# Node update of a graph layer with a routed FFN: router logits from the unnormalised row, softmax division split over two engines

## Chip, cores, metric

One core of a Trainium2 chip runs the whole kernel in one launch. The metric is the device time of that launch in microseconds, lower is better. PE is the matmul engine (its weight loads have a track of their own, PEld), DVE the vector engine, ACT the scalar engine, POOL GpSimd, SP the engine that issues most DMAs.

## What is computed

The input is 6250 nodes of 512 features and 100000 edges sorted by target. Cut to what matters here:

```
x1  = x + rst / max(denom, 1e-16)          # rst, denom: sums over a node's edges, 8 heads of 64 features
ln  = (x1 - mean(x1)) / sqrt(var(x1) + eps)
logits = ln @ Wr + br                      # 8 experts
e   = argmax(logits)                       # top 1, its gate is softmax over one value, so 1
y   = x1 + relu(ln @ W1[e] + b1[e]) @ W2[e] + b2[e]
```

## The kernel before, in words

Five phases, each a block of its own in which every engine has its own program, with a barrier between blocks. `prepare_phase` normalises and projects all nodes, `message_phase` gathers rows for 784 tiles of 128 edges and leaves per node 512 message sums and 8 denominators in the DRAM tensor `sums`. Both are untouched.

`node_update_phase` (L931) walks over NT = 49 tiles of 128 nodes. `tiles` unrolls the first 8 tiles, loops over passes of 8 (the PE program: passes of 4), and unrolls the rest. Per tile:

- SP: `load` brings the tile of `sums` (L967, `agg`, 260 KB) and of `x` (L968, `xt`, 256 KB) into rings of 8, five tiles ahead; `store` (L972) writes `row`, which is x1 and two more columns, to `x1_rows` in DRAM (257 KB) once `xn` is ready. The router's weights `wr` (L961) and bias `brb` (L962) are loaded first.
- DVE: `denominator` (L997, L998) makes 1/max(denom, 1e-16) for one tile, three tiles ahead; `add_mean` adds x and the averaged messages (L1005), takes statistics (L1007) and writes mean and variance into the row's two extra columns (L1009, after a one-element instruction, L110); `normalise` overwrites the variance by its inverse root (L1014) and writes the normalised tile `xn` (L1016); `keep_routes` (L1021) adds the bias to the logits and keeps them in `c.route`.
- ACT: `average` multiplies the 8 heads by their inverse denominators, one instruction a head (L1051), three tiles ahead; `root` takes the square root of the variance (L1057); `copy` brings the transposed tile from PSUM to SBUF (L1062).
- PE: `transpose` turns the four 128x128 pieces of `xn` (L1087); `route` multiplies them by `wr` (L1094), four matmuls with 8 moving columns each, recorded as eight weight loads. The order is transpose(i+1), route(i).
- POOL does nothing in this phase.

`route_phase` (L1108) then assigns each node a slot in the list of its expert. SP meanwhile loads all FFN weights (L1150 to L1154). `ffn_phase` (L1252) takes 56 tiles of listed nodes: POOL gathers rows of `x1_rows` (L1282), DVE normalises with the mean and inverse root from the row's two extra columns (L1304), PE transposes (L1372), multiplies (L1379), transposes (L1387), multiplies (L1394), ACT copies (L1349) and applies relu (L1354), DVE adds biases and residual (L1310, L1316, L1317), POOL scatters (L1289).

Of the kernel before, what the change touches and what calls it, by code (L numbers as in the profile page):

```python
# [13 lines left out]
P = 128  # L14
N = 6250
E = 100000
D = 512
# [913 lines left out]
def node_update_phase(nc, c, x, sums, x1_rows, Wr, br):  # L931

    R = 8
    with ExitStack() as ctx:
        sb, ps, sem = tensors(nc, ctx, "upd")
        wr = sb("wr", [P, KC, NX])
        brb = sb("brb", [P, NX])
        agg = sb("agg", [P, R, SUM])
        xt = sb("xt", [P, R, D])
        den = sb("den", [P, 2, H])  # L940
        rst = sb("rst", [P, 2, D])
        stats = sb("stats", [P, 2, 6])
        std = sb("std", [P, 2, 1])
        row = sb("row", [P, 4, XROW])
        xn = sb("xn", [P, 2, D])
        xT = sb("xT", [P, 2, D])
        ps_t = [ps(f"t{i}", [P, D]) for i in range(2)]
        ps_r = [ps(f"r{i}", [P, NX]) for i in range(2)]
        weights_in = sem("weights_in")
        tile_in = [sem(f"tile_in{i}") for i in range(R)]  # L950
        row_out = [sem(f"row_out{i}") for i in range(4)]
        den_ready, averaged = sem("den_ready"), sem("averaged")
        added, moments, std_ready, xn_ready = sem("added"), sem("moments"), sem("std_ready"), sem("xn_ready")
        transposed, copied, routed, routes_read, ordered = (sem("transposed"), sem("copied"), sem("routed"),
                                                            sem("routes_read"), sem("ordered"))
        exists = below(NT)
# [3 lines left out]
        def _(sp):  # L960
            sp.dma_start(wr[:, :, :], Wr.rearrange("(k p) n -> p k n", p=P)).then_inc(weights_in, 16)  # L961
            sp.dma_start(brb[:, :], br.rearrange("(o n) -> o n", o=1).broadcast_to([P, NX])).then_inc(weights_in, 16)  # L962

# [6 lines left out]
            def store(i, r):  # L970
                sp.wait_ge(xn_ready, i + 1)
                sp.dma_start(x1_rows[bass.ds(i * P, P), :], row[:, r]).then_inc(row_out[r], 16)  # L972

            def step(i, r, k):
                if exists(i + 5):
                    load(i + 5, (r + 5) % R)
                if not isinstance(i, int) or i > 0:
                    store(i - 1, (r + 3) % 4)

            for i in range(5):  # L980
                load(i, i)
            tiles(sp, None, NT, R, step)
            store(NT - 1, (NT - 1) % 4)
            for r in range(4):
                sp.wait_ge(row_out[r], 16 * -(-(NT - r) // 4))

        @block.vector
        def _(dve):
            link = Chain(dve, ordered)
            dve.wait_ge(weights_in, 32)  # L990

            def denominator(i, r, k):

                s = r % 2
                dve.wait_ge(tile_in[r], 32 * (k + 1))
# [519 lines left out]
```

## Time and profile before

| | before |
|---|---|
| median of 3 runs | 1751.94 us (1750.99 to 1752.94) |
| the profiled execution: its time | 1752.64 us |
| its span, first to last instruction | 1750.5 us |
| busy share of the span: PE, PEld, DVE, ACT, POOL | 85%, 69%, 73%, 30%, 55% |
| mean granted TensorE clock | 0.901 |

The node update takes about 148 of the 1750.5 us (from 1311 to 1459). In the page's picture of the span in 40 slices these are four slices in which PE, DVE and ACT are all busy for nine tenths, the granted clock is 0.5, and the DMA engines are at nine tenths too. The update ends with a barrier and everything later starts from it, so a microsecond gained there is gained at the end unless something later gives it back. Busy shares over the span say nothing of this phase; the views below are of it alone.

### The profile page before, as it was taken

What the parts mean: (1) busy time and instruction counts of PE and PEld (TensorE: products, weight loads), DVE (VectorE), ACT (ScalarE), POOL (GpSimd) and SP (SyncE); (2) the same over time, 40 slices, a digit from 0 to 9 for tenths busy, and PEclk for the clock granted to TensorE, in tenths of its full rate; (3) what the DMA queues carried; (4) which work ended last, traced back from release to release, by engine and by line L of the source; (5) the groups of instructions that cost most, each with busy time, mean ns of one, the idle gap of its engine ahead of it and who ended that gap; (6) DMA issues with size and microseconds to landing.
All of it is one profiled execution on the core that took longest, in us unless ns stands there. A gap on an engine that the chain in (4) does not pass through costs nothing. (4 is left out here: it accounts for less than half of the span.)

```text
span 1750.5 us, 40495 instructions
## 1 busy us (share of the span) xinstructions
PE 1479.8 (85%) x8584; PEld 1204.4 (69%) x8585; DVE 1282.4 (73%) x3469; ACT 531.9 (30%) x2033; POOL 964.4 (55%) x1093
## 2 busy tenths in 40 slices
PE   4999939888888888888898888988787994799996
PEld 3888827667676767766677667777666993566664
DVE  5756568878878878877888768888758998455553
ACT  1321112222222222223222323332219991122221
POOL 2300047777777777777777777777730003444442
PEclk9999969999999899999899989999995555899998
DMA  5444458878888888888888888888849987433331
GB/s 190 143 133 133 130 173 236 237 236 243 242 252 242 243 247 248 248 239 269 249 247 254 254 249 259 267 259 254 255 135 302 284 269 270 134 124 120 121 117 41
DMA packets 136685, 374.16 MB, mean 214 GB/s; under 512 B 23344, under 2 KB 27442, under 8 KB 136204
## 3 DMA queue, kind: packets, MB, share of 16 engines
q0 software_dynamic: 75968, 250.03, 48.8%
q1 hardware_dynamic: 52316, 93.79, 16.3%
q10 hardware_dynamic: 8208, 28.58, 4.9%
q14 instruction: 171, 1.40, 0.2%
q8 instruction: 22, 0.36, 0.1%
HBM read 320.29 MB, written 54.70 MB: 214 GB/s over the span
## 5 line engine op out<-in xcount | busy, mean ns | idle before, releaser
L584 POOL DMA_INDIRECT msg_rows<-node_table,msg_index x832 | 794.2, 955 | 237.8 <-issue 225.9
L855 PE MATMUL msg_ps_sum<-msg_message,msg_hot 128*128 128x260 f32 x3328 | 841.9, 408 | 28.8 <-DVE msg_message L643 23.6
L855 PEld LDWEIGHTS msg_ps_sum<-msg_message,msg_hot 128*128 128x128 f32 x3328 | 650.0, 201 | 135.7 <-issue 33.1
L643 DVE TENSOR_TENSOR msg_message<-msg_rows,msg_ps_chain 128x2048 f32<-128x2048 f32 x208 | 473.4, 2276 | 0.0
L757 ACT COPY msg_stage<-logit 128x48 bf16 x832 | 190.6, 231 | 175.0 <-issue 102.9
L840 PEld LDWEIGHTS msg_ps_chain<-msg_stage,msg_hotT 128*128 128x128 bf16 x2496 | 87.1, 96 | 174.5 <-issue 138.1
L840 PE MATMUL msg_ps_chain<-msg_stage,msg_hotT 128*128 128x16 bf16 x2496 | 93.5, 170 | 124.3 <-ACT msg_stage L757 116.0
L625 DVE TENSOR_SCALAR msg_hot<-lane,step_dst 128x128 f32<-128x128 f32 x832 | 187.3, 297 | 0.0
L455 PE MATMUL prp_ps_v<-proj,prp_xT 128*128 128x264 f32 x784 | 184.6, 389 | 0.0
L763 ACT ACTIVATE msg_ps_chain<-msg_z 128x32 f32<-128x32 f32 x208 | 41.8, 201 | 447.3 <-DVE msg_z L637 327.2
L455 PEld LDWEIGHTS prp_ps_v<-proj,prp_xT 128*128 128x128 f32 x784 | 146.7, 192 | 23.1
L634 DVE TENSOR_TENSOR msg_z<-msg_rows,msg_ps_chain 128x32 f32<-128x32 f32 x208 | 38.2, 183 | 121.4 <-issue 89.7
L1289 POOL DMA_INDIRECT out<-ffn_yo,nodes x56 | 56.7, 1013 | 119.4 <-DVE ffn_yo L1317 119.4
L1161 POOL TENSOR_SCALAR rou_place<-lane,rou_row_of 128x128 bf16<-128x128 f32 x14 | 15.6, 1133 | 183.9 <-DVE rou_row_of L1204 183.9
L1379 PE MATMUL ffn_ps_h<-w,ffn_xT 128*128 x448 | 108.2, 385 | 4.0 <-ACT ffn_xT L1349 3.4
L1394 PE MATMUL ffn_ps_y<-w,ffn_hT 128*128 x224 | 105.4, 593 | 0.6 <-ACT ffn_hT L1354 0.6
L1051 ACT ACTIVATE upd_rst<-upd_agg,upd_den 128x64 f32<-128x64 f32 x392 | 98.8, 337 | 8.8 <-DVE upd_den L998 8.8
L1316 DVE TENSOR_TENSOR ffn_yo<-ffn_ps_y,b2b 128x512 f32<-128x512 f32 x56 | 38.7, 692 | 74.4 <-PE ffn_ps_y L1394 74.4
L1379 PEld LDWEIGHTS ffn_ps_h<-w,ffn_xT 128*128 128x128 f32 x448 | 81.8, 193 | 14.6 <-issue 5.4
L1094 PEld LDWEIGHTS upd_ps_r<-upd_wr,upd_xT 128*128 128x128 f32 x392 | 89.5, 333 | 0.0
L575 POOL MEMSET msg_junk<- 1x9 f32 x1 | 0.1, 98 | 157.8 <-POOLq L125 157.8
L1094 PE MATMUL upd_ps_r<-upd_wr,upd_xT 128*128 128x8 f32 x392 | 83.9, 344 | 0.0
(188 smaller groups left out, 1310.9 us busy)
## 6 DMA issues: line engine op xcount, KB each, us to landing
msg_dst_wide<-dst_rows ACTq DMA_DIRECT2D x52, 512.0 KB
msg_rows<-node_table,msg_index POOLq DMA_INDIRECT x832, 3.9
node_table<-prp_row SPq DMA_DIRECT2D x49, 260.0 KB, 2.1
sums<-msg_out SPq DMA_DIRECT2D x49, 260.0 KB, 4.1
upd_agg<-sums SPq DMA_DIRECT2D x49, 260.0 KB, 3.7
x_rows<-upd_row SPq DMA_DIRECT2D x49, 257.0 KB, 3.9
prp_xt<-in_x SPq DMA_DIRECT2D x48, 256.0 KB, 2.8
upd_xt<-in_x SPq DMA_DIRECT2D x48, 256.0 KB, 4.5
```

Source lines behind the costliest of these rows:

```text
L455: ins = pe.matmul(ps_v[s][:, half, 0:PROJ // 2], xT[:, s, k * P:(k + 1) * P], w.proj[:, k, half * (PROJ // 2):(half + 1) * (PROJ // 2)], s ...
L584: pool.indirect_dma_start(out=rows[:, r, j], out_offset=None, in_=table, in_offset=bass.IndirectOffsetOnAxis(ap=index[:, r, j:j + 1], axis ...
L625: ins = dve.tensor_scalar(hot[:, q, j], c.lane[:, :], c.step_dst[:, bass.ds(g * G + j, 1)], None, ALU.is_equal)
L643: dve.tensor_tensor(message[:, b, :, 0:D].rearrange("p g (h f) -> p g h f", h=H), rows[:, q, :, 0:D].rearrange("p g (h f) -> p g h f", h=H ...
L757: ins = act.copy(stage[:, b, j].rearrange("p a l -> p (a l)"), c.logit3[:, bass.ds(at, 6 * H)])
L840: ins = pe.matmul(ps_er[e][:, j], hotT[:, e, j], stage[:, b, j, part], start=part == 0, stop=part == 2)
L855: ins = pe.matmul(ps_sum[:, half * BANK:][:, bass.ds(at, SUM // 2)], hot[:, q, j], message[:, q % 2, j, half * (SUM // 2):(half + 1) * (SU ...
L1051: ins = act.activation(rst[:, s, h * HD:(h + 1) * HD], agg[:, r, h * HD:(h + 1) * HD], ACT.Identity, scale=den[:, s, h:h + 1])
L1094: ins = pe.matmul(ps_r[s][:, :], xT[:, s, k * P:(k + 1) * P], wr[:, k], start=k == 0, stop=k == KC - 1)
L1289: pool.indirect_dma_start(out=y, out_offset=bass.IndirectOffsetOnAxis(ap=c.nodes[:, t:t + 1], axis=0), in_=yo[:, t % 2], in_offset=None, b ...
L1379: ins = pe.matmul(ps_h[:, s], xT[:, s, k * P:(k + 1) * P], f.w1[:, k, bass.ds(e * HID, HID)], start=k == 0, stop=k == KC - 1)
L1394: ins = pe.matmul(ps_y[s][:, :], hT[:, s, k * P:(k + 1) * P], f.w2[:, k, bass.ds(e * D, D)], start=k == 0, stop=k == HC - 1)
```

## The change

The router's product is now taken of x1 itself. With s = the column sums of Wr, ln @ Wr + br = (x1 @ Wr - mean * s) * rstd + br, and this is done for many tiles at once on DVE (`normalise_routes`): tiles 0 to 39 in the middle of step 44, tiles 40 to 48 at the end. The column sums come from four matmuls of ones against `wr` ahead of the first transpose. `xn`, the per-tile root and the per-tile inverse are gone from this phase. `x1_rows` now holds the variance, and the FFN phase takes root (ACT) and inverse (DVE) for each of its tiles. Heads 0 to 3 are divided on ACT, heads 4 to 7 on POOL in one instruction with a broadcast operand; POOL also copies mean and variance aside. Denominators are made for two tiles at once, four tiles ahead. SP loads six tiles ahead, stores after `moments`, and loads `wr` third and `brb` last. PE's order is transpose(i), route(i-1), in passes of 8. The core of the diff:

```
 def node_update_phase(...):
+    A = 4
+    ON_ACT = 4
+    EARLY = NT // R * R - R
...
             def store(i, r):
-                sp.wait_ge(xn_ready, i + 1)
+                sp.wait_ge(moments, i + 1)
...
             def step(i, r, k):
-                if exists(i + 5):
-                    load(i + 5, (r + 5) % R)
+                if exists(i + 6):
+                    load(i + 6, (r + 6) % R)
                 if not isinstance(i, int) or i > 0:
                     store(i - 1, (r + 3) % A)
-            for i in range(5):
+            for i in range(2):
                 load(i, i)
+            sp.dma_start(wr[:, :, :], ...).then_inc(weights_in, 16)
+            for i in range(2, 6):
+                load(i, i)
+            sp.dma_start(brb[:, :], ...).then_inc(weights_in, 16)
...
+            def denominators(i, r, k, n):
+                for a in range(n):
+                    dve.wait_ge(tile_in[r + a], 32 * (k + 1))
+                wait(dve, averaged, i + n - R)
+                wait(dve, scaled, i + n - R)
+                link(dve.tensor_scalar(den[:, r:r + n], agg[:, r:r + n, D:SUM], 1e-16, None, ALU.max))
+                dve.reciprocal(den[:, r:r + n], den[:, r:r + n]).then_inc(den_ready, n)
             def add_mean(i, r, turn):
                 dve.wait_ge(averaged, i + 1)
+                dve.wait_ge(scaled, i + 1)
+                wait(dve, row_out[s], 16 * turn)
+                wait(dve, transposed, i - A + 1)
+                wait(dve, moments_kept, i - A + 1)
...
-            def normalise(i, r):
-                dve.wait_ge(std_ready, i + 1)
-                link(dve.reciprocal(row[:, r, D + 1:XROW], std[:, s]))
-                dve.tensor_scalar(xn[:, s], row[:, r, 0:D], row[:, r, D:D + 1], row[:, r, D + 1:XROW],
-                                  ALU.subtract, ALU.mult).then_inc(xn_ready, 1)
...
+            def normalise_routes(first, last, kept, turn):
+                n = last - first
+                dve.wait_ge(rooted, turn)
+                dve.wait_ge(routes_read, kept)
+                dve.reciprocal(rstd[:, first:last], rstd[:, first:last])
+                link(dve.tensor_tensor(shift[:, first:last], <mean, broadcast>, <columns, broadcast>, ALU.mult))
+                link(dve.tensor_tensor(routes, routes, shift[:, first:last], ALU.subtract))
+                link(dve.tensor_tensor(routes, routes, <rstd, broadcast>, ALU.mult))
+                link(dve.tensor_tensor(routes, routes, <brb, broadcast>, ALU.add))
+            denominators(0, 0, 0, 2)
+            denominators(2, 2, 0, 2)
             def step(i, r, k):
+                if r % 2 == 0 and exists(i + 4):
+                    denominators(i + 4, (r + 4) % R, k + (r + 4) // R, 2 if exists(i + 5) else 1)
+                add_mean(i, r, R // A * k + r // A)
+                if isinstance(i, int) and i == 1:
+                    dve.wait_ge(columns_summed, 1)
+                    dve.tensor_copy(columns[:, :], ps_columns[:, :])
+                if not isinstance(i, int) or i > 1:
+                    keep_routes(i - 2, r % 2)
+                if isinstance(i, int) and i == EARLY + 4:
+                    normalise_routes(0, EARLY, EARLY, 1)
...
+        @block.gpsimd
+            def scale(i, r):
+                pool.wait_ge(den_ready, i + 1)
+                wait(pool, added, i - A + 1)
+                pool.tensor_tensor(rst[:, s, at:D]..., agg[:, r, at:D]..., den[:, r, ON_ACT:H]<broadcast>, ALU.mult).then_inc(scaled, 1)
+            def keep_moments(i, s):
+                pool.wait_ge(moments, i + 1)
+                pool.tensor_copy(moved_mean[:, bass.ds(i, 1), :], row[:, s:s + 1, D:XROW]).then_inc(moments_kept, 1)
+            scale(0, 0)
+            scale(1, 1)
+            def step(i, r, k):
+                if exists(i + 2):
+                    scale(i + 2, (r + 2) % R)
+                keep_moments(i, r % A)
...
         @block.scalar
-                for h in range(H):
+                for h in range(ON_ACT):
...
-            def root(i, r): ...
+            def roots(first, last):
+                act.wait_ge(moments_kept, last)
+                act.activation(rstd[:, first:last], moved_mean[:, first:last, 1], ACT.Sqrt, ...)
...
+                if exists(i + 2):
+                    average(i + 2, (r + 2) % R)
+                if not isinstance(i, int) or i > 0:
+                    copy(i - 1, (r + 1) % 2)
+                if isinstance(i, int) and i == EARLY + 1:
+                    roots(0, EARLY)
...
             pe.wait_ge(weights_in, 32)
+            for k in range(KC):
+                ins = pe.matmul(ps_columns[:, :], c.ones[:, :], wr[:, k], start=k == 0, stop=k == KC - 1)
+            ins.then_inc(columns_summed, 1)
             def step(i, r, k):
-                if exists(i + 1):
-                    transpose(i + 1, (r + 1) % 2)
-                route(i, r % 2)
-            tiles(pe, None, NT, 4, step)
+                transpose(i, r % A)
+                if not isinstance(i, int) or i > 0:
+                    route(i - 1, (r + 1) % 2)
+            tiles(pe, None, NT, R, step)
+            route(NT - 1, (NT - 1) % 2)
 def ffn_phase(...):
             def normalise(t, r, turn):
+                dve.wait_ge(std_ready, t + 1)
                 dve.wait_ge(gathered[r], 16 * (turn + 1))
+                link(dve.reciprocal(std[:, r % 4], std[:, r % 4]))
...
         @block.scalar
+            def root(t, r, turn):
+                act.wait_ge(gathered[r], 16 * (turn + 1))
+                wait(act, xn_ready, t - 3)
+                act.activation(std[:, r % 4], rows[:, r, D + 1:XROW], ACT.Sqrt, ...).then_inc(std_ready, 1)
+            for t in range(3):
+                root(t, t, 0)
             copy(0, 0)
             copy(1, 1)
             def step(t, r, k):
                 relu(t, r % 2)
+                if exists(t + 3):
+                    root(t + 3, (r + 3) % R, k + (r + 3) // R)
```

## Rows read from the trace of the kernel before

**Rows 1.** Windows, middle of the update: busy us per engine, clock, DMA share, GB/s

```profile
1335.00:1437.00 102.00, 96.98 (x446) 93.51 (x445) 94.40 (x334) 99.74 (x371) 0.00 (x0) 0.50 0.96 288
```

**Rows 2.** Timeline, one tile of the update: start, duration, engine, line, operation

```profile
1374.23 2.02 ACT L1051 ACTIVATE upd_rst<-upd_agg,upd_den 128x64 f32<-128x64 f32 x8
1374.55 0.68 DVE L1005 TENSOR_TENSOR upd_row<-upd_xt,upd_rst 128x512 f32<-128x512 f32 x1
1374.69 0.71 PEld L1087 LDWEIGHTS upd_ps_t<-ident,upd_xn 128*128 128x128 f32 x4 [0.17 <-DVE upd_xn L1016]
...
1374.85 0.35 SPq L972 DMA_DIRECT2D x_rows<-upd_row  x1
...
1375.39 1.83 PEld L1094 LDWEIGHTS upd_ps_r<-upd_wr,upd_xT 128*128 128x128 f32 x8
...
1376.05 0.33 SPq L968 DMA_DIRECT2D upd_xt<-in_x  x1
...
1376.22 0.17 DVE L997 TENSOR_SCALAR upd_den<-upd_agg 128x8 f32<-128x8 f32 x1
...
1376.46 0.56 ACT L1062 COPY upd_xT<-upd_ps_t 128x512 f32<-128x512 f32 x1
1376.59 0.17 DVE L1014 RECIPROCAL upd_row<-upd_std 128x1 f32<-128x1 f32 x1
1376.79 0.55 DVE L1016 TENSOR_SCALAR upd_xn<-upd_row 128x512 f32<-128x512 f32 x1
...
1377.25 0.69 DVE L1005 TENSOR_TENSOR upd_row<-upd_xt,upd_rst 128x512 f32<-128x512 f32 x1
1377.39 0.71 PEld L1087 LDWEIGHTS upd_ps_t<-ident,upd_xn 128*128 128x128 f32 x4 [0.17 <-DVE upd_xn L1016]
```

**Rows 3.** Timeline: transposes of tiles 4 and 48, last routes, last logits kept

```profile
1333.28 0.71 PEld L1087 LDWEIGHTS upd_ps_t<-ident,upd_xn 128*128 128x128 f32 x4 [0.17 <-DVE upd_xn L1016]
...
1454.24 0.72 PEld L1087 LDWEIGHTS upd_ps_t<-ident,upd_xn 128*128 128x128 f32 x4 [0.18 <-DVE upd_xn L1016]
...
1454.94 3.54 PEld L1094 LDWEIGHTS upd_ps_r<-upd_wr,upd_xT 128*128 128x128 f32 x16
...
1458.61 0.17 DVE L1021 TENSOR_TENSOR route<-upd_ps_r,upd_brb 128x8 f32<-128x8 f32 x1 [1.54 <-PE upd_ps_r L1094]
```

**Rows 4.** Windows, the first loads of the update alone (columns as in rows 1)

```profile
1318.00:1322.00 4.00, 0.00 (x0) 0.00 (x0) 3.35 (x10) 3.97 (x14) 0.00 (x0) 0.50 1.05 405
```

**Rows 5.** DMA issues of x tiles from 1312 to 1320, then from 1330 to 1340: median us to landing

```profile
upd_xt<-in_x SPq DMA_DIRECT2D x7, 256.0 KB, 5.6
...
upd_xt<-in_x SPq DMA_DIRECT2D x4, 256.0 KB, 4.5
```

**Rows 6.** Timeline of SP: the update's first DMA, and its 14th

```profile
1310.98 0.40 SPq L961 DMA_DIRECT2D upd_wr<-in_L_ffn_Wr  x1
...
1317.57 0.45 SPq L968 DMA_DIRECT2D upd_xt<-in_x  x1
```

**Rows 7.** POOL arithmetic elsewhere: ns min/median/max, first and last start

```profile
L230 POOL TENSOR_TENSOR wlog<-wlog,attn x4: 1260/1261/1270, 15.7 to 19.3; 128x512 f32<-128x512 f32 x4
...
L1161 POOL TENSOR_SCALAR rou_place<-lane,rou_row_of x14: 613/1026/1591, 1471.8 to 1485.9; 128x128 bf16<-128x128 f32 x14
```

**Rows 8.** Route phase, a DVE operation of 392 columns on SBUF

```profile
1460.69 0.57 DVE L1176 TENSOR_TENSOR rou_score<-rou_score,rou_rank 128x392 f32<-128x392 f32 x1
```

**Rows 9.** The update's one table load on ACT: ns min/median/max

```profile
L1057 ACT ACT_TABLE_LOAD  x1: 1283/1283/1283, 1320.7 to 1320.7; - x1
```

**Rows 10.** Timeline, start of the FFN phase, and one wait of a later tile

```profile
1497.47 0.59 ACT L1349 COPY ffn_xT<-ffn_ps_x 128x512 f32<-128x512 f32 x1 [41.49 <-PE ffn_ps_x L1372]
...
1498.43 3.06 PEld L1379 LDWEIGHTS ffn_ps_h<-w,ffn_xT 128*128 128x128 f32 x8
...
1498.58 0.60 DVE L1304 TENSOR_SCALAR ffn_xn<-ffn_rows 128x512 f32<-128x512 f32 x1 [0.98 <-DMA ffn_rows<-x_rows,nodes]
...
1510.38 0.42 DVE L1310 TENSOR_TENSOR ffn_h<-ffn_ps_h,b1b 128x256 f32<-128x256 f32 x1 [0.50 <-PE ffn_ps_h L1379]
```

More of the change, by code:

```diff
@@ L1006, in add_mean @@
                 dve.wait_ge(added, i + 1)
[L1007 removed]
+                link(dve.bn_stats(stats[:, s % 2], row[:, s, 0:D]))
                 carry_wait(dve, c)
[L1009 to L1017 removed]
+                dve.bn_aggr(row[:, s, D:XROW], stats[:, s % 2]).then_inc(moments, 1)
@@ L1040, in _ @@
-            tiles(dve, link, NT, R, step)
-            keep_routes(NT - 1, (NT - 1) % 2)
+                dve.tensor_scalar(c.route[:, bass.ds(i * NX, NX)], ps_r[s][:, :], 1.0, None, ALU.mult).then_inc(routes_read, 1)
+            def normalise_routes(first, last, kept, turn):
+                n = last - first
+                routes = c.route[:, first * NX:last * NX].rearrange("p (t e) -> p t e", e=NX)
+                wide = [P, n, NX]
+                dve.wait_ge(rooted, turn)
+                dve.wait_ge(routes_read, kept)
+                dve.reciprocal(rstd[:, first:last], rstd[:, first:last])
+                link(dve.tensor_tensor(shift[:, first:last], moved_mean[:, first:last, 0].unsqueeze(2).broadcast_to(wide),
+                                       columns[:, :].unsqueeze(1).broadcast_to(wide), ALU.mult))
+                link(dve.tensor_tensor(routes, routes, shift[:, first:last], ALU.subtract))
+                link(dve.tensor_tensor(routes, routes, rstd[:, first:last].unsqueeze(2).broadcast_to(wide), ALU.mult))
+                link(dve.tensor_tensor(routes, routes, brb[:, :].unsqueeze(1).broadcast_to(wide), ALU.add))
@@ L1045, in average @@
             def average(i, r):
-                s = r % 2
                 act.wait_ge(den_ready, i + 1)
-                wait(act, added, i - 1)
-                for h in range(H):
-                    ins = act.activation(rst[:, s, h * HD:(h + 1) * HD], agg[:, r, h * HD:(h + 1) * HD], ACT.Identity,
-                                         scale=den[:, s, h:h + 1])
+                wait(act, added, i - A + 1)
+                for h in range(ON_ACT):
+                    ins = act.activation(rst[:, r % A, h * HD:(h + 1) * HD], agg[:, r, h * HD:(h + 1) * HD], ACT.Identity,
+                                         scale=den[:, r, h:h + 1])
                 ins.then_inc(averaged, 1)
-            def root(i, r):
-                act.wait_ge(moments, i + 1)
-                act.activation(std[:, r % 2], row[:, r, D + 1:XROW], ACT.Sqrt, bias=c.eps[:, 0:1]).then_inc(std_ready, 1)
+            def roots(first, last):
+                act.wait_ge(moments_kept, last)
+                act.activation(rstd[:, first:last], moved_mean[:, first:last, 1], ACT.Sqrt, bias=c.eps[:, 0:1]).then_inc(rooted, 1)
             def copy(i, s):
```

93 lines of the change are left out of this document (38 added, 55 removed).

## The prediction

> **What bounds the kernel now.** I read the page's 40 slices first, for where the update lies, then the windows of its middle. There PE, DVE and ACT are each busy for over nine tenths, ACT most of all: 99.74 of 102 us [rows 1]. Three engines near full mean that taking load off two moves the bound only as far as the third. The timeline of one tile says how far. From one transpose to the next is 1377.39 - 1374.69 = 2.70 us [rows 2]. ACT has no gap in it: 2.02 us of averages, a root, a copy. PE waits 0.17 us for DVE's `xn` in each tile, and DVE's `xn` waits for ACT's root. From tile 4 to tile 48 the mean is (1454.24 - 1333.28) / 44 = 2.749 us [rows 3]: 2.70 and some 0.05 for loop turns. The granted clock is 0.50, the lower of PE's two levels (1.2 GHz), all through [rows 1].
>
> **PE's own pace.** At this clock the transposes' loads take 1375.39 - 1374.69 = 0.70 us until the routes' loads begin [rows 2]. Sixteen route loads in a row took 3.54 us [rows 3], eight 1.83 [rows 2], so eight more cost 1.71. A PE that never waits needs 0.70 + 1.71 = 2.41 us a tile. The change leaves its matmuls per tile as they are.
>
> **DVE and ACT after it.** DVE turns in the same 2.70 us. Out go the inverse (1376.79 - 1376.59 = 0.20) and `xn` (1377.25 - 1376.79 = 0.46) [rows 2]; a denominator pair (1376.59 - 1376.22 = 0.37 a tile) is made once for two tiles, half of it saved: 2.70 - 0.20 - 0.46 - 0.18 = 1.86 us. ACT keeps half its averages and the copy: 1.0 + 0.56 = about 1.6. Neither bounds.
>
> **POOL.** Its new multiply has 256 columns. Nearest row: the same operation on 512 columns, 1.26 us [rows 7], so 0.63 by half. The other bound comes from `rou_place`, 128 columns in up to 1.591 us beside a busy DVE [rows 7], so up to 3.2 for 256. I take 0.63, since that row is the same operation and type; with a small copy POOL needs about 0.9 us a tile.
>
> That `rou_place` spreads from 613 to 1591 ns says that POOL can be held up while DVE works [rows 7]. The Trainium skill (SBUF — State Buffer, Who interferes with whom) says that a DVE operation with two SBUF inputs and a GpSimd operation that reads SBUF exclude each other for a whole instruction, and the first to start wins. By that rule DVE's add (0.69 us) would wait for POOL's 0.63 in the worst case, DVE would turn in 1.86 + 0.63 = 2.49 instead of 1.86, and the gain per tile would shrink by 0.08 us against PE's 2.41. I leave it out of the sum: the multiply starts just after `moments`, when DVE mostly waits for routes or for a landing anyway.
>
> **DMA and its delay.** A tile moves 260 + 256 + 257 KB = 792 thousand bytes. At 2.41 us that is 328 GB/s. The share of 0.96 at 288 GB/s [rows 1] looks full, but the first loads alone ran at 405 GB/s with share 1.05 [rows 4]: the share counts waiting, bandwidth is left. The delay matters more. The new order puts load(i+6) behind store(i-2), which waits for `moments` of i-2, and every second step DVE stands still until two tiles four and five ahead have landed. `moments` to the issue of the x load is one store and two loads, 1376.05 - 1374.85 = 1.20 us [rows 2]. Landing takes 4.5 us at today's rate and 5.6 when the queue is full [rows 5]; at 328 GB/s, on the line between 288 and 405, 4.5 + 1.1 * 40 / 117 = 4.9. Between the landing and the `moments` that frees the next but one pair lie two DVE turns, 3.72. So four tiles need at least 3.72 + 1.20 + 4.9 = 9.8, 2.45 a tile; 2.41 (PE) if landing takes 4.5, and 2.63 at 5.6. I take 2.45 and today's 0.05 for loop turns: **2.50**. From tile 4 to 48: 44 * (2.749 - 2.50) = **11.0 us gained**.
>
> **The start.** SP now issues 13 DMAs ahead of `brb`. Fourteen took 1317.57 + 0.45 - 1310.98 = 7.04 us, 0.50 each [rows 6], so `brb` goes out at 1317.5 and lands at 1322.0 to 1323.1 [rows 5]. PE then sums columns (8 loads, 1.83) and starts tile 0 at about 1324.4. DVE now waits for tiles 0 to 5 before its first add: x of tile 5 issued at 1317.0, landed by 1322.6, denominators 0.4, add 0.7: 1323.7, just ahead of PE. The table load (1.283 us [rows 9]), which now lies in the start, goes. The loads for tiles 8 and 9 wait for `moments` of tiles 0 and 1 (about 1326.3), so tile 4 is transposed at about 1333.5 against 1333.28 now [rows 3]: **0.2 lost**, between 1.5 won and 2 lost.
>
> **The middle and the end.** The early `normalise_routes` has one small and four operations of 320 columns. 392 columns take 0.57 [rows 8], 8 take 0.17 [rows 3], so 320 take 0.50: 0.2 + 4 * 0.53 = 2.3 us on DVE in step 44. Tile 45's add comes at 2.3 + 0.7 = 3.0 to 3.2 against the 2.41 that PE needs: **0.8 lost**. The Sqrt table load (1.283) and the root in ACT's step 41 fit: 1.6 + 1.6 = 3.2 us, and the copy that follows is wanted 3.1 us after its transpose starts. At the end four operations of 72 columns (0.24 and 0.03 each) and one small one follow the last logits: **1.2 lost**. The last two routes stay as they are.
>
> **The FFN phase.** ACT must take the roots of tiles 0 to 2 before its first copy, so that copy waits for the third gather (landed by 1498.5 [rows 10]): it starts at about 1498.7 and not at 1497.47, and the first product starts at about 1499.3 and not at 1498.43: **0.9 lost**. Later tiles: the inverse adds 0.20 on DVE ahead of an add that finds 0.50 us of idle time [rows 10]; roots go on ACT, idle most of the time. With 56 tiles, 0.05 us of leak each would be 3 us; I take nothing. No table is loaded between root and relu: the traced FFN phase, in which relu follows the update's Sqrt, has no table load.
>
> **Sum:** 11.0 - 0.2 - 0.8 - 1.2 - 0.9 = 7.9 us gained. The profiled execution took 1752.64 us (span 1750.5, 2.1 around it), 0.7 above the median of 1751.94. Against the median: 1751.94 - 7.9 = **1744.0 us**. About 0.2%, 3.5 us, can be told from no change.
>
> **Rivals.**
> - *The landings bind.* Two rows ahead of the pair are all that the loads have, where the old order gave more. At 5.6 us of delay the turn is 2.63, with loop turns 2.68: 44 * 0.07 = 3.0, less 3.1, so 1751.8: no change. For: the share of 0.96 and 5.6 in the start [rows 1, 5]. Against: the bandwidth of rows 4. Chance 0.20.
> - *POOL becomes the bound.* Price: the multiply at the median of `rou_place` per column, 2 * 1.026 = 2.05, and the copy with its waits up to 1.0, so 3.05 us a tile [rows 7]; 44 * (3.05 - 2.75) = 13 and 3.1 more: 1768. It decides from 2.75 us of POOL, or of DVE held by POOL, per tile. For: the spread of `rou_place`. Against: rows of the same operation at 1.26 for twice the columns. Chance 0.12.
> - *PE's clock rises* once its waits go. Then PE drops out and the landing loop (2.37 at 4.5 us) or DVE binds: 44 * 0.33 = 14.5, less 3.1: 1740.5. Against: PE is busy for 96.98 of 102 us already and still at 0.50 [rows 1]. Chance 0.08.
> - *Not what it says:* the taken-off work is paid again in the FFN, by 0.1 us in each of 56 tiles: 1749.6, still a little faster. Against: the 0.50 us of idle time [rows 10]. Chance 0.05.
> - The forecast itself, 1740 to 1748: 0.55.
>
> **Numbers.** Its own range is from a turn of 2.41 with 1.5 won at the start (1738.5) to one of 2.60 (1748.5). The range to hold 8 in 10 reaches from the clock case to the landing case with a bad start: 1738 to 1754; POOL as the bound is left out. Faster by over 0.2%: 0.55 + 0.08 + part of the FFN and landing cases = 0.67. Same: 0.20. Slower: 0.13.
>
> **What would show it.** Transposes 2.45 to 2.55 us apart, at clock 0.50; PE's idle time before the transposes gone, or owed to an add that came late because DVE's denominators waited for the landing of `xt`; POOL's multiply at 0.6 to 0.7 us; a first transpose near 1324; a gap of about 0.8 at tile 45; the update's end some 9 us earlier and the FFN phase as long as before but for its first tile. It is wrong if POOL's operations are over 2 us, if the granted clock leaves 0.50, or if the turn stays at 2.7.

## The result, and the profile after

The kernel after the change took **1754.32 us** (median of 20 executions, 1751.58 to 1757.66), the kernel before 1752.1 us beside it: ratio 1.0015, 95% interval 1.0009 to 1.0022. It is slower by 0.15%, within the 0.2% that was called no change, and above the range of 1738 to 1754. The forecast of 7.9 us gained did not come.

Because the message phase ahead of the update ends up to 7 us earlier or later in kernels that are identical up to there, positions in two traces can't be compared. Lengths of stages can. Each is counted from its own first event (us; before's profiled execution, then after's):

| stage | before | after | forecast |
|---|---|---|---|
| update: first DMA to tile 4's transposes | 22.30 | 21.91 | 0.2 longer |
| turn from one tile's transposes to the next, tiles 4 to 43 | 2.75 | 2.668 | 2.50 |
| turns 43 to 44, 44 to 45 | 2.70, 2.70 | 4.99, 4.28 | 2.5, 3.3 |
| last transposes to route phase | 4.82 | 6.43 | 6.0 |
| whole update | 148.08 | 148.84 | 8.8 shorter |
| FFN: first gather to first `h` | 10.01 | 11.28 | 0.9 longer |
| first to second `h` | 4.15 | 5.22 | same |
| second `h` to last `y` | 230.98 | 231.95 | same |

The update lost 0.8 us instead of gaining 8.8, and the FFN phase lost 3.3 instead of 0.9. The first is most of the miss. (The two stages together lost 4.1 us by these two traces; the medians are 2.2 apart, and the message phase ahead of them varies by more than that.) The windows of the update's middle in the kernel after (columns as in [rows 1], which they answer to):

```profile
1332.00:1434.00 102.00, 95.31 (x459) 94.43 (x459) 75.07 (x229) 60.42 (x194) 38.57 (x77) 0.50 0.94 290
```

ACT fell from 99.74 to 60.42 of 102 us, DVE from 94.40 to 75.07, POOL took 38.57. So the load came off. But PE, meant to become the bound without pause, is busy for 95.31: now nothing is full. The groups of instructions between 1310 and 1460 name what DVE waits for (busy us, mean ns | idle us before them, and what ended it):

```profile
L1127 PEld LDWEIGHTS upd_ps_t<-ident,upd_row 128*128 128x128 f32 x196 | 40.9, 246 | 12.4 <-DVE upd_row L1016 8.2 <-issue 4.0
L1069 POOL TENSOR_TENSOR upd_rst<-upd_agg,upd_den 128x256 f32<-128x256 f32 x49 | 37.2, 760 | 28.3 <-DVE upd_den L1006 27.0 <-issue 1.1
L1005 DVE TENSOR_SCALAR upd_den<-upd_agg 128x16 f32<-128x16 f32 (+1 forms) x25 | 5.7, 230 | 39.3 <-DMA upd_xt<-in_x 37.1 <-POOL upd_rst L1069 2.0
```

DVE's pair of denominators, one small instruction in two tiles, stands behind 37.1 us of waiting for the landing of x: 13 of these are the first landing, 5 more lie ahead of the first row, 19 in the turns behind it. The 2.0 us that the view puts down to POOL are landings too: in all three places x landed 0.1 us before DVE went on. POOL's multiply takes 0.76 us: it is no bound. One such wait in the timeline (start, length, instruction; in brackets the idle time before it and what ended it), and one round of what sets it:

```profile
1381.48 2.42 SPq L971 DMA_DIRECT2D upd_agg<-sums  x1
1384.09 0.33 SPq L972 DMA_DIRECT2D upd_xt<-in_x  x1
...
1388.70 0.17 DVE L1005 TENSOR_SCALAR upd_den<-upd_agg 128x16 f32<-128x16 f32 x1 [2.46 <-DMA upd_xt<-in_x]
...
1389.28 0.69 DVE L1016 TENSOR_TENSOR upd_row<-upd_xt,upd_rst 128x512 f32<-128x512 f32 x1
...
1390.02 0.71 PEld L1127 LDWEIGHTS upd_ps_t<-ident,upd_row 128*128 128x128 f32 x4 [1.73 <-DVE upd_row L1016]
...
1390.89 0.13 DVE L1024 TENSOR_SCALAR route<-upd_ps_r 128x8 f32 x1
...
1391.16 0.69 DVE L1016 TENSOR_TENSOR upd_row<-upd_xt,upd_rst 128x512 f32<-128x512 f32 x1
...
1393.04 0.36 SPq L976 DMA_DIRECT2D x_rows<-upd_row  x1
...
1394.25 0.33 SPq L972 DMA_DIRECT2D upd_xt<-in_x  x1
...
1398.37 0.18 DVE L1005 TENSOR_SCALAR upd_den<-upd_agg 128x16 f32<-128x16 f32 x1 [0.50 <-POOL upd_rst L1069]
```

Read it as a ring. The x load issued at 1384.09 lets DVE go on 4.61 us later, at 1388.70, and PE, starved for 1.73 us, transposes at 1390.02. From there to the store of the second tile DVE takes 1393.04 - 1388.70 = 4.34 us: 0.58 for the pair of denominators, twice 1.88 for the tiles. From that store to the next x load that a pair waits for SP takes 1.21, and the load has to land: this one after 4.0 us, 0.1 before its pair at 1398.37. The median of all x loads in the stretch is 4.7. One round for four tiles is thus about 4.34 + 1.21 + 4.7 = 10.25 us, **2.56 a tile**, already above PE's own 2.45.

The rounds themselves are longer. The 19 pairs between 1333 and 1431 show rounds from 9.7 to 12.4 us, 10.8 in the mean of eight that join up (from the pair at 1339.77 to that at 1425.97), which is 2.69 a tile. Added up over all 18 rounds in the loop, from the pair of tiles 8 and 9 on, the mean round of 10.78 is 4.46 of DVE, 1.22 of SP, 4.95 until the load lands and 0.15 until DVE starts. The x loads that stand in the ring are every second one, and they take 4.95 in the mean, more than the median of all; that, DVE's 4.46 and the 0.15 are the difference from 2.56. The longest round, 12.4, is the one with the 2.42 us DMA issue above; the shortest, 9.7, has a landing of 4.0. Late landings lengthen a round and early ones shorten it.

The stretch around tile 44 holds two more waits:

```profile
1429.06 0.32 SPq L972 DMA_DIRECT2D upd_xt<-in_x  x1
...
1437.85 0.17 DVE L1005 TENSOR_SCALAR upd_den<-upd_agg 128x8 f32<-128x8 f32 x1 [2.89 <-DMA upd_xt<-in_x]
...
1439.38 0.71 PEld L1127 LDWEIGHTS upd_ps_t<-ident,upd_row 128*128 128x128 f32 x4 [2.27 <-DVE upd_row L1016]
...
1442.92 0.69 DVE L1016 TENSOR_TENSOR upd_row<-upd_xt,upd_rst 128x512 f32<-128x512 f32 x1
1443.66 0.72 PEld L1127 LDWEIGHTS upd_ps_t<-ident,upd_row 128*128 128x128 f32 x4 [1.76 <-DVE upd_row L1016]
```

The first is the last tile of x, issued at 1429.06 and waited for until 8.8 us later. The second is the early `normalise_routes`, the forecast gap at tile 45.

### The profile page after: what moved, and what is told of

It is laid out like the page before. It is cut to its first block and busy times, and to the rows that moved or that the text cites. A ratio compares the mean times of both kernels' runs of the same rounds, so it can differ in the third digit from the quotient of the medians.

```text
span 1752.1 us, 40630 instructions
## 1 busy us (share of the span) xinstructions
PE 1472.1 (84%) x8592; PEld 1201.7 (69%) x8593; DVE 1265.2 (72%) x3390; ACT 480.6 (27%) x1846; POOL 1013.5 (58%) x1191
## 5 line engine op out<-in xcount | busy, mean ns | idle before, releaser
L455 PEld LDWEIGHTS prp_ps_v<-proj,prp_xT 128*128 128x128 f32 x784 | 147.4, 193 | 22.9
L618 DVE TENSOR_SCALAR msg_hotT<-msg_dst_wide,part 128x512 bf16<-128x512 bf16 x208 | 75.6, 365 | 0.1
L642 DVE TENSOR_SCALAR msg_message<-msg_ps_chain 128x32 f32<-128x32 f32 x208 | 38.9, 187 | 47.9 <-PE msg_ps_sum L855 45.0
```

Source lines behind the costliest of these rows:

```text
L455: ins = pe.matmul(ps_v[s][:, half, 0:PROJ // 2], xT[:, s, k * P:(k + 1) * P], w.proj[:, k, half * (PROJ // 2):(half + 1) * (PROJ // 2)], s ...
L618: dve.tensor_scalar(hotT[:, q % S].rearrange("p g n -> p (g n)"), dst_wide[:, q // WG % 2, q % WG], c.part[:, 0:1], None, ALU.is_equal).th ...
```

## The experiments

**Theory 1: the landing ring sets the turn.** Rivals: POOL's pass, or its quarrel with DVE over SBUF; the DMA engines' bandwidth; the reordered start and end alone. Each run below was timed against the kernel before on its own chip.

### Denominators two tiles ahead instead of four

```diff
-            denominators(2, 2, 0, 2)
-                if r % 2 == 0 and exists(i + 4):
-                    denominators(i + 4, ...)
+                if r % 2 == 0 and exists(i + 2):
+                    denominators(i + 2, ...)
```

> The changed kernel, but each pair of denominators is made two tiles ahead and not four, so DVE stands still only if a load issued six tiles ahead has not landed four tiles later. Theory (the loop from moments over store, load and landing to the denominators sets the turn, 2.67 us from tile 4 to 43): with two more turns of slack the waits of DVE for xt vanish and the turn falls to PE's own 2.46 us, so 39 tiles give 8 us; the wait of 2.5 us for the last x tile ahead of tile 44 goes too; update stage 138 us against 148.8, whole kernel near 1744. Rival (POOL's multiply holds DVE's port, or POOL is late): turn stays at 2.6 or more and only the last tile's wait goes, whole kernel near 1752. Rival (the DMA engines are full at share 0.95): turn stays near 2.65 and waits for xt stay.

Measured: 1743.81 us against 1752.22, ratio 0.9953 (0.9941 to 0.9966). The ring now spans six tiles: (4.34 + 1.2 + 4.9) / 6 = 1.74 us a tile, far under PE's pace: its x loads had landed 4.2 us, in the mean, before their pair was made. The windows of the middle:

```profile
1332.00:1434.00 102.00, 99.61 (x485) 99.16 (x485) 84.31 (x245) 62.47 (x202) 44.92 (x80) 0.50 0.92 295
```

PE is as good as full (99.61 of 102 us), the turn is 2.505, the update 138.8 us instead of 148.8, and DVE waits for x once after the first landing (2.4 us in all, against 24.0). It moves the same bytes at a higher rate, so bandwidth was not the bound. This alone gives back what the forecast had wanted, 1743.8 against 1744.0. That the two agree so closely is partly luck: the update is 9.3 us shorter than before, where 8.8 were forecast, and the FFN phase lost 3.2 in this profile, where 0.9 were.

### The FFN's order of roots and copies

```diff
-            for t in range(3):
-                root(t, t, 0)
+            root(0, 0, 0)
+            root(1, 1, 0)
             copy(0, 0)
+            root(2, 2, 0)
             copy(1, 1)
```

> The changed kernel, but in the FFN phase ACT copies tile 0 before it takes the root of tile 2. Theory (the first copy waits for the third gather and with that moves the start by 0.9 us and the rise of PE's clock by another 1.3): first product 0.6 to 0.9 us earlier after the first gather, FFN phase 1 to 2.3 us shorter than the changed kernel's. Rival (the FFN's extra 3.3 us come from the root and inverse in every tile): FFN phase shorter by under 0.5 us. Whole kernel 1752 to 1753.5 by the theory, 1754 by the rival.

Measured: 1755.34 us, ratio 1.0015 (1.0002 to 1.0027), no different from the change itself. The first `h` comes 10.95 us after the first gather instead of 11.28. Over all profiles it comes after 10.20 to 11.38 us with the old order (seven kernels, 11.0 in the mean) and after 9.75 to 10.95 with the new one (six kernels, 10.4), so the order may be worth half a microsecond, too little for the whole time to show. The second turn was 4.18 instead of 5.22, but it was so too in runs with the old order (4.14 in the run with the loads five ahead): that microsecond is when the clock rose in that execution, not the order of the copies. The update, which this edit does not touch, took 2.4 us more than in the profile of the change, with a turn of 2.700: so much a turn bound by landings varies by itself.

### Six heads on ACT, two on POOL

```diff
-    ON_ACT = 4
+    ON_ACT = 6
```

> The changed kernel, but POOL multiplies two heads (128 columns) and ACT six. Theory (landing loop): no change of the turn, 2.67, whole kernel within 1 us of the changed kernel. Rival (POOL's multiply costs DVE its port): the turn falls by up to 0.1 us a tile, 4 us over the update.

Measured: 1753.53 us, ratio 1.0011 (1.0001 to 1.0021); turn 2.660, where the unchanged update had 2.668 and 2.700. POOL in the middle of the update:

```profile
L1069 POOL TENSOR_TENSOR upd_rst<-upd_agg,upd_den 128x128 f32<-128x128 f32 x39 | 22.6, 581 | 1.3 <-issue 1.1
L1005 DVE TENSOR_SCALAR upd_den<-upd_agg 128x16 f32<-128x16 f32 x19 | 3.5, 183 | 17.0 <-DMA upd_xt<-in_x 16.6 <-POOL upd_rst L1069 0.4
```

POOL has less to do and the turn does not move; the waits for x stay. POOL is out as the bound.

### The FFN part alone, on the update of before

The kernel before with the inverse left out of the rows and taken in the FFN phase:

```diff
-                link(dve.reciprocal(row[:, r, D + 1:XROW], std[:, s]))
+                link(dve.reciprocal(std[:, s], std[:, s]))
...
+            for t in range(3):
+                root(t, t, 0)
```

> The kernel before, but its rows keep the variance and the FFN phase takes root and inverse as in the changed kernel; the update is otherwise as before. Theory: costs what the FFN phase lost in the changed kernel, 2 to 3.3 us (1754 to 1755.5), the update unchanged at 148 us. Rival (only the start of the FFN counts, and the rest was chance of where the clock rose): 0.9 to 1.2 us.

Measured: 1753.19 us, ratio 1.0006 (0.9997 to 1.0016): from 0.5 us gained to 2.8 lost, so no cost is shown by the times. Its trace has the first `h` 0.2 us later and 0.6 us more over the remaining tiles, 0.9 in the whole phase. In the profiles of the thirteen kernels with this part the FFN phase took from 245.63 to 248.45 us, 246.9 in the mean, against 245.14 in the one profile before. The longest was the one after the change. So its 3.3 us are partly chance; by these single profiles the part costs between 0.5 and 2 (estimate).

### Loads five ahead: the ring made tighter

If the theory is right, it must also say what happens in the other direction. With x loaded five tiles ahead and denominators still four ahead, the ring spans two tiles.

```diff
-                if exists(i + 6):
-                    load(i + 6, (r + 6) % R)
+                if exists(i + 5):
+                    load(i + 5, (r + 5) % R)
...
-            for i in range(2, 6):
+            for i in range(2, 5):
```

> The changed kernel with its loads five tiles ahead and not six, denominators still in pairs four ahead. Theory (landing loop): the x tile of a pair is then issued only after moments of the tile two before, so two tiles need 2.05 us of DVE, 1.2 of issues and 4.7 of landing: a turn of 3.9 to 4.1 us in place of 2.67, update 205 to 215 us, whole kernel near 1815. Rival (DMA bandwidth or the port sets the turn): one tile fewer in flight costs little, turn under 3 us, whole kernel under 1770.

Measured, one execution: 1807.06 us beside 1751.89; turn 3.875, just under the 3.9 to 4.1 expected, update 201 us. The views of the middle, windows and waits (engine, line and what it waited for: us in all, times, longest):

```profile
1332.00:1434.00 102.00, 66.46 (x315) 65.25 (x316) 50.42 (x157) 40.18 (x130) 26.08 (x52) 0.50 0.69 202
```

```profile
DVE upd_den L1005 <- DMA upd_xt<-in_x: 45.7, 13, 4.9
```

A ring of two tiles is 0.58 + 1.88 + 1.21 + 4.1 (this run's median landing) = 7.8 us, 3.88 a tile; measured 3.875. The same terms thus give 3.88 for two tiles, 2.56 for four and, for six, less than PE needs; measured 3.875, 2.668 and 2.505. Full DMA engines or a slow POOL would not do this: fewer bytes moved per microsecond (202 GB/s against 290), POOL was busy for 26 of 102 us, and the turn was longer by 1.2.

### The last tile of x in two pieces

The last tile has 106 rows.

```diff
-                sp.dma_start(xt[0:n, r], x[bass.ds(i * P, n), :])...
+                    sp.dma_start(xt[0:96, r], x[bass.ds(i * P, 96), :])...
+                    sp.dma_start(xt[96:n, r], x[bass.ds(i * P + 96, n - 96), :])...
```

> The changed kernel with the last x tile (106 rows) brought by two DMAs, of 96 and of 10 rows. Theory (a load of 106 rows lands some 4 us later than one of 128, since its rows fall on fewer of the 16 DMA engines, and DVE waits for it in step 44): the wait of 2.9 us ahead of the last denominators goes to under 1 us and the transposes of tiles 43 and 44 come under 3.5 us apart and not 4.99, 2 us less in all. Rival (it is late because everything queued lands late there): the wait stays.

Measured: 1754.36 us, ratio 1.0016 (1.0007 to 1.0025). The last denominators no longer wait:

```profile
1434.08 0.18 DVE L1010 TENSOR_SCALAR upd_den<-upd_agg 128x16 f32<-128x16 f32 x1 [1.84 <-DMA upd_xt<-in_x]
...
1438.10 0.17 DVE L1010 TENSOR_SCALAR upd_den<-upd_agg 128x8 f32<-128x8 f32 x1
```

Turn 43 to 44 fell from 4.99 to 2.45 us, and turn 44 to 45 from 4.28 to 3.88: 2.9 us less, as the theory had it. Yet the update, 147.4 us, is shorter by only 1.5, and the whole shows nothing. The rest was lost where the edit changes nothing: 0.9 us up to tile 4, and 0.5 in the turns from 4 to 43, which still wait for landings (1.84 us above). In this kernel that scatter hides a gain of 2.9 us.

### Two ahead, and the normalisation spread over four steps

The kernel with denominators two ahead, with the reordered FFN start, and one instruction group of `normalise_routes` in each of steps 44 to 47 instead of all in step 44:

```diff
-                if isinstance(i, int) and i == EARLY + 4:
-                    normalise_routes(0, EARLY, EARLY, 1)
+                if isinstance(i, int) and EARLY + 4 <= i < EARLY + 8:
+                    normalise_routes(0, EARLY, EARLY, 1, (i - EARLY - 4,))
```

> Denominators two ahead as in e1, the early normalise_routes cut into four parts of one wide operation in steps 44 to 47, and the FFN phase's first copy ahead of the third root. Theory: the 1.4 us that tile 45 came late in e1 goes to 0.2 or less, the FFN phase's first product comes 0.3 to 0.6 us earlier; 1.5 us less than e1, near 1742.3, 0.56% under the kernel before. Rival (the gap at tile 45 is not DVE's work): same as e1, 1743.8.

Measured: 1742.43 us, ratio 0.9942 (0.9926 to 0.9958). The turns from tile 43 on are 2.45 or 2.46: the gap at tile 45 (3.83 with the denominators two ahead alone) is gone, 1.4 us by the trace. The medians differ by as much, but the two intervals overlap, so the whole time does not show it by itself.

### Two idle matmuls a tile

With PE's work at the low clock now the bound, the rival that I had put at 0.08 can be tried by itself: the kernel with denominators two ahead, and matmuls that nobody reads.

```diff
+                for _ in range(2):
+                    pe.matmul(ps_idle[:, :], c.ones16[:, :], c.zeros_bf[:, :], start=True, stop=True)
```

> e1 with two matmuls per tile of 512 columns whose result nobody reads, added after each tile's routes. Theory A (PE's clock stays at the lower level because its work streams few columns, and such matmuls lift it): the granted clock of the update goes towards 1.0, PE's own work falls to about 1.8 us a tile and DMA or DVE set a turn of 2.1 to 2.4, update 125 to 132 us, whole kernel 1735 to 1738. Theory B (the clock does not rise): the two matmuls add 0.85 us at the lower level, turn 3.3, update 178, whole kernel near 1783.

Measured: 1769.63 us, ratio 1.0111 (1.0095 to 1.0128). Neither theory as written: the granted clock rose and fell again.

```profile
1325.00:1345.00 20.00, 19.12 (x133) 16.24 (x132) 16.69 (x51) 14.03 (x46) 9.86 (x17) 0.84 0.97 324
1345.00:1365.00 20.00, 20.00 (x88) 17.11 (x89) 13.40 (x39) 9.25 (x30) 5.98 (x13) 0.50 0.88 282
```

From 1326 to 1339 it was at 1.00 (2.4 GHz) and the turn was 1.68 us at first, faster than DVE makes the rows. Then PE ran out of tiles, as the timeline shows just before the fall:

```profile
1337.86 0.65 PE L1127 MATMUL upd_ps_t<-ident,upd_row 128*128 128x128 f32 x4 [0.72 <-DVE upd_row L1017]
1338.35 0.96 PE L1134 MATMUL upd_ps_r<-upd_wr,upd_xT 128*128 128x8 f32 x8
1339.16 0.85 PE L1147 MATMUL upd_ps_idle<-zeros_bf,ones 128*128 128x512 bf16 x2
1339.81 1.09 PE L1127 MATMUL upd_ps_t<-ident,upd_row 128*128 128x128 f32 x4
1340.69 1.72 PE L1134 MATMUL upd_ps_r<-upd_wr,upd_xT 128*128 128x8 f32 x8
```

The same four transposes take 0.65 and then 1.09, the same routes 0.96 and then 1.72. It stayed at 0.50 to the end, with the added work in each turn: 3.23.

### The weights loaded first

The kernel of the spread normalisation, with `wr` and `brb` ahead of the loads of the tiles:

```diff
-            for i in range(2):
-                load(i, i)
             sp.dma_start(wr[:, :, :], ...)
-            for i in range(2, 6):
-                load(i, i)
             sp.dma_start(brb[:, :], ...)
+            for i in range(6):
+                load(i, i)
```

> The kernel with denominators two tiles ahead and the node list's normalisation spread over steps 44 to 47, and besides it the router weight and bias loads are issued ahead of the tiles' first loads instead of behind six of them. In that kernel the first transposes came 14.86 us after the update's first DMA and TensorE's first work waited for the bias row's landing. Theory A (the bias row is the last thing the first tile waits for): the first transposes come 1 to 2 us earlier (13 to 14 us after the start), turn unchanged at 2.50, update 138 to 139, whole time 1740.5 to 1741.5. Theory B (the landings of the first tiles' own rows set the start, the bias is late only beside them): they are now issued two DMAs later, so the first transposes stay at 14 to 15 us and the whole time at 1742 to 1743.

Measured: 1738.84 us against 1752.98, ratio 0.9926 (0.9912 to 0.9939). The start went as theory A says, by more than it said. In the whole time the two medians are 3.6 us apart but on different chips; by the ratios, 0.9942 and 0.9926, it is 2.8, and the intervals overlap. The start:

```profile
1307.75 0.40 SPq L984 DMA_DIRECT2D upd_wr<-in_L_ffn_Wr  x1
...
1311.31 0.93 PEld L1140 LDWEIGHTS upd_ps_columns<-upd_wr,ones 128*128 128x128 f32 x4 [7.12 <-DMA upd_brb<-in_L_ffn_br]
...
1318.44 0.71 PEld L1128 LDWEIGHTS upd_ps_t<-ident,upd_row 128*128 128x128 f32 x4 [5.35 <-DVE upd_row L1014]
```

The column sums are made at 1311.31 while the first rows are still on their way, and the first transposes come 10.69 us after the first DMA, against 14.86. That 14.86 is the latest of all: the eight other kernels with `brb` last have 12.5 to 13.8, so 2 to 3 us is the likelier gain (estimate). In the kernel after, PE idled 14.5 us up to `brb`'s landing at 1319.42, but there it cost only 0.6 us: with denominators four ahead DVE's first add came at 1319.71 anyway, behind the landing of x of tile 5, and the first transposes at 1320.94.

### Four idle matmuls a tile

On the kernel of the spread normalisation:

```diff
+                for _ in range(4):
+                    pe.matmul(ps_idle[:, :], c.ones16[:, :], c.zeros_bf[:, :], start=True, stop=True)
```

> The kernel with denominators two tiles ahead and the spread normalisation, plus four 512-column bf16 matmuls per tile whose result nobody reads (the run with two lifted the granted clock to 1.00 for 13 us, then lost it again). Theory A (with more columns streamed the clock stays at 1.00 through the stage): TensorE needs 1.34 + 0.86 = 2.2 us a tile, turn 2.3 to 2.5 (the landings or VectorE set it), update 130 to 140, whole 1731 to 1742. Theory B (it falls again as soon as TensorE waits for a tile, and then the added work is at 0.50): the turn is 2.46 + 1.7 = 4.1 us, update 200 to 215, whole 1800 to 1817.

Measured: 1734.35 us against 1752.98, ratio 0.9898 (0.9883 to 0.9913). Theory A:

```profile
1332.00:1434.00 102.00, 97.92 (x702) 73.45 (x711) 87.53 (x266) 64.68 (x212) 49.38 (x86) 1.00 0.91 307
```

The clock was at 1.00 through the middle. The turn is 2.31. PE's own 2.11 shows only in the unrolled tiles at both ends; in the loop a pass of eight tiles takes 18.95 us, 2.37 a tile. There DVE sets the pace: it waits for no landing, and its longest pause, 0.59 us once a pass, was ended by nothing that the profile shows. In each pass it makes eight rows and four pairs of denominators, and two of its eight adds are stretched by POOL (last section). With more work PE gets more done.

### Weights first with four, and with three, idle matmuls

The two edits above together, and then with one matmul fewer:

```diff
-                for _ in range(4):
+                for _ in range(3):
```

> The two last gains in one kernel: router weight and bias loaded first (the update started its transposes 4.2 us earlier and the whole took 3.6 us less than the same kernel without it), and four idle 512-column bf16 matmuls per tile (turn 2.31, whole 8.1 us less). Theory A (they add: one acts on the start, the other on the turn): update 125 to 127, whole 1730 to 1731.5. Theory B (TensorE now starts on work while tiles still land, pauses for VectorE behind the first tile, and the clock isn't raised or is raised late): turn above 2.5 in part of the stage, whole 1735 to 1760.

Measured: 1734.25 us, ratio 0.9896 (0.9879 to 0.9913): no better than four idle matmuls alone. Neither theory holds as written: the clock held, but the whole gained nothing that shows. The update took 127.4 us against 129.5; 3 us came off at the start (first transposes 10.47 us in, against 13.43), 1.2 went back in the turns (2.331 instead of 2.303 over all 44). The rest of the difference lies in the message phase and the FFN, which these edits don't touch; with each ratio known to 0.15 to 0.17%, a gain of 2 us can neither be shown nor excluded.

> As the kernel with the weights first and four idle matmuls, with three of them. At clock 1.00 TensorE needs 1.34 + 3 x 0.215 = 2.0 us a tile instead of 2.2, so that something else sets the turn (POOL's and VectorE's passes and the landings, which in the run with four gave 2.31 beside TensorE's 2.11). Theory A (TensorE's share of the turn counts and the clock holds): turn 2.2, whole 3 to 5 us below the one with four. Theory B (something else sets the turn, the clock holds): turn 2.30, both kernels equal within 0.1%. Theory C (with more idle time per tile the clock falls again, as with two): turn 3.2 to 3.7, whole 1770 to 1790.

Measured: 1789.73 us in the median of six (1771 to 1799; 1783.2 without the slowest), ratio 1.0192 (1.0145 to 1.024): theory C. The profile is of an execution of 1778.9.

```profile
1340.00:1360.00 20.00, 17.92 (x133) 13.61 (x134) 16.59 (x53) 11.87 (x40) 9.29 (x17) 1.00 1.01 350
1360.00:1380.00 20.00, 18.48 (x83) 14.63 (x83) 14.08 (x39) 10.35 (x35) 7.36 (x13) 0.58 0.94 307
1380.00:1400.00 20.00, 19.77 (x83) 15.98 (x85) 11.26 (x33) 8.38 (x26) 4.66 (x11) 0.50 0.78 215
```

At 1.00 the turn came near the same 2.37 that DVE gives, PE paused more (17.92 busy of 20, against 18.9 with four), and at about 1363, after a pause of 1.05 us, the clock fell and did not come back in the stage: 3.65 a tile. One matmul fewer a tile made the kernel some 50 us slower. The 28 us between the fastest and the slowest execution may be the moment at which the clock fell; only one was traced.

## Why the prediction was wrong

**The step that failed** is the one that ends "I take 2.45 and today's 0.05 for loop turns: 2.50". The mechanism was named, in the same paragraph and as the first rival; the ring's size was wrong. Term by term, for four tiles:

- **DVE between a landing and the store that frees the next pair:** taken as two turns of 1.86, 3.72 in all, measured 4.34 in the rows shown and 4.46 in the mean. This is most of the miss, 0.15 to 0.19 a tile. The 1.86 was what was left of the old turn of 2.70 once the parts that go were subtracted, a share of the denominators included. Of the new program one pair of denominators takes 0.58 and not 0.37, and a tile without them 1.88 and not 2.70 - 0.20 - 0.46 - 0.37 = 1.67. The 0.21 lies behind the copy of the logits, which used to start the next instruction after 0.06 us and now does so after 0.27 (1391.16 - 1390.89 above); in the unrolled tiles it is 0.05 there too. Why the loop makes this difference stays open.

```profile
1376.16 0.13 DVE L1021 TENSOR_TENSOR route<-upd_ps_r,upd_brb 128x8 f32 x1
1376.22 0.17 DVE L997 TENSOR_SCALAR upd_den<-upd_agg 128x8 f32<-128x8 f32 x1
```

(These two from the kernel before, the next two from the kernel after, in the unrolled tiles.)

```profile
1428.09 0.12 DVE L1024 TENSOR_SCALAR route<-upd_ps_r 128x8 f32<-128x8 f32 x1
1428.14 0.69 DVE L1016 TENSOR_TENSOR upd_row<-upd_xt,upd_rst 128x512 f32<-128x512 f32 x1
```

- **The landing** was right: 4.9 taken, 4.95 measured for the loads in the ring, with 0.15 until DVE starts. SP too: 1.20 taken, 1.22 measured.
- **The sum:** with its other terms as they were and 4.34 for DVE the ring comes to 2.61 a tile, well above the 2.41 of PE, and with 4.46 and 5.1 to 2.69. The 0.05 for loop turns does not come on top of it: the measured turn is 2.668, and the rounds in the loop are 2.69.

39 turns at 2.668 instead of 2.50 are 6.6 of the 9.6 us by which the update missed; the turns to tiles 44 and 45 are 3.5, and the other turns, the start and the end nearly cancel. The rival "the landings bind" had the turn at 2.68 and the time at 1751.8 (its own terms add up to 1752.0), and it got 0.20. It names what bound, but its turn is right by luck: it has landings of 5.6 us with DVE at 3.72, where the trace has 4.95 with DVE at 4.46. The prediction's own sign of being wrong, a turn that stays at 2.7, came.

**PE's own pace:** 2.41 forecast, 2.45 measured where it binds.

```profile
1375.06 0.90 PEld L1127 LDWEIGHTS upd_ps_t<-ident,upd_row 128*128 128x128 f32 x4
1375.95 1.83 PEld L1134 LDWEIGHTS upd_ps_r<-upd_wr,upd_xT 128*128 128x128 f32 x8
```

The four transposes' loads take 0.89 us when PE comes to them without a pause (1375.06 to 1375.95 in the trace after), where I took 0.70 from rows that followed a wait; the eight route loads then take 1.56, not 1.71. Two errors that nearly cancel, and that cost nothing while the ring bound.

**DVE and ACT:** ACT right, 1.6 a tile. That neither bounds by itself is right as well, but DVE's turn, 1.86 forecast, is 2.17 (4.34 for two tiles), and this is the term that failed above. At the higher clock, in the run with four idle matmuls, DVE does bind, at 2.37.

**POOL:** right, 0.63 taken for the multiply. 0.61 us alone, 0.76 in the mean, and moving two heads away changed nothing that shows.

**The start:** sized right (0.2 lost forecast, 0.4 gained). `brb` landed at 1319.42, 11.0 us after the first DMA, as forecast, and DVE's first add came just then, so its place cost 0.6 us. It is in the kernels with denominators two ahead, where DVE starts earlier, that it cost 2 to 3.

**The middle:** 0.8 forecast; tile 45's turn was 1.8 over PE's pace. The operations ran from 1440.30 to 1442.89, 2.6 us against 2.3, and DVE came into step 44 already 2.89 us late. Where it was not late, in the run with denominators two ahead, the turn was 3.83, 1.4 over. So 0.8 was too little by itself. The wait for the last x tile at tile 44 was not forecast at all.

**The end:** 1.2 forecast, 1.6 measured.

**The FFN:** 0.9 forecast, 3.3 in the profiled execution, 0.9 in the FFN part alone. "I take nothing" for the later tiles was too little by 0.6 to 1.0, and one microsecond was the clock's rise: in the kernel after, the granted clock was 0.50 from 1500 to 1504 and 0.77 from 1504 to 1508, in the kernel before 0.79 and 1.00.

**The clock:** as forecast it stayed at 0.50 in the kernel after. The rival that it rises once PE's waits go was refuted by the run with denominators two ahead: PE busy for 99.61 of 102 us, clock 0.50. What lifted it was other work on PE, not fewer pauses.

## What to carry to other kernels

When a load, a wait and a store form a ring over n tiles, write down every instruction that stands in it, add up what they will take in the new program, gaps between them included, and divide by n. What is left of the old turn after a subtraction is not that sum. If the result lies within a tenth of the next limit, ask first what makes n larger: here it was one number, four to two, worth 0.6% against the kernel after. A change that unloads two engines has no price until the third and the rings have been priced. Ask at the end what PE would do at the other clock: it was worth 0.4% more (0.9942 to 0.9898).

## What the runs showed of the hardware

**POOL and DVE hold each other up.** Two pairs from the run with four idle matmuls:

```profile
1381.57 0.69 DVE L1017 TENSOR_TENSOR upd_row<-upd_xt,upd_rst 128x512 f32<-128x512 f32 x1
1381.60 1.13 POOL L1073 TENSOR_TENSOR upd_rst<-upd_agg,upd_den 128x256 f32<-128x256 f32 x1 [0.47 <-DVE upd_den L1007]
...
1385.85 0.61 POOL L1073 TENSOR_TENSOR upd_rst<-upd_agg,upd_den 128x256 f32<-128x256 f32 x1 [0.36 <-DVE upd_den L1007]
1385.89 1.12 DVE L1017 TENSOR_TENSOR upd_row<-upd_xt,upd_rst 128x512 f32<-128x512 f32 x1
```

Whichever starts first takes its own 0.69 or 0.61 us, the other is stretched to 1.1: by the other's time less a little. In that kernel the mean multiply is 0.94 us and the mean add 0.77; where the landings bind it costs nothing that shows, by the run with six heads on ACT. The Trainium skill (SBUF — State Buffer, Who interferes with whom) says that such a pair exclude each other for a whole instruction and the first to start wins. These rows agree with the order, and with the size up to 0.14 us: waiting out the first would make the second 1.26 or 1.27 us, and it took 1.12 and 1.13.

**A load of 106 rows was waited for until 8.8 us after its issue,** where loads of 128 rows took 4.7 in the median, although it carries fewer bytes; as 96 and 10 rows it was there before it was wanted. By the Trainium skill (DMA: Bandwidth & Descriptors, Why a DMA increments its semaphore by 16 and not by 1) the number of DMA engines is the largest up to 16 that divides the outer dimension: two for 106, sixteen for 96. The rows agree with that in direction; they do not show the engines.

**The granted clock in a stage of small fp32 matmuls.** With PE busy for 99.61 of 102 us (97.7%) it stayed at 0.50. With four 512-column bf16 matmuls a tile added it was 1.00 for over 100 us, and waits of up to 0.62 us did not end that. With two it was 1.00 for 13 us and fell after PE had waited 0.72 us, with three for some 35 us and fell after a wait of 1.05 us. In neither case did it rise again in the stage, although PE was then busy for 100 and 98.9% of the windows shown. Added work that raised the clock but did not keep it there made the kernel slower than without it: 1769.6 and 1789.7 us against 1743.8 and 1738.8. Each of these levels is from one traced execution.
